# A two-layer graph network: bias split, self interaction, second-layer products and a widening moved

### Which function is being tuned?

```python
h = jnp.maximum(_layernorm(x), 0.0)
x = x + L0(h)      # edge messages + self interaction
h = jnp.maximum(_layernorm(x), 0.0)
x = x + L1(h)      # two SAGE layers
# L0: w = relu(edge_feat @ W1 + b1) @ W2 + b2 per edge (53125 edges), products with h[src],
#     segment_sum over dst; then the self interaction
out0 = out0 + SI_SCALE * (s @ si_w0)
out1 = out1 + SI_SCALE * jnp.einsum('nim,io->nom', v, si_w1)
# L1, twice: mean of x[src] over dst
agg = segment_sum(x[src], dst) / maximum(deg, 1)[:, None]
h   = relu(agg1 @ W1_l + b1 + x @ W1_r)
out = agg2 @ W2_l + b2 + h @ W2_r       # agg2 from h
```

### What does the change do?

Four things are moved or cut differently:

- In the prologue TensorE's waits for the edge weights and the bias rows stand behind the self-interaction products instead of ahead of them. VectorE scales `si` and splits the bias right after the spread of the bases, ahead of its work on the indices.
- The `sage2` products take the 64 columns that hold weights (128 before) and go in five portions of five blocks to banks 3 to 7; the semaphore counts portions.
- Phase 2 copies and splits each portion of h as it comes; the part for x is added afterwards, and the wait for it stands ahead of the batch sums.
- VectorE's widening of unit 0 is issued ahead of the turned sums (phase 1) and ahead of the portions (phase 2), instead of behind the split.

```diff
@@ -58,6 +58,7 @@
 PIECE = BLOCKS // PIECES
 BANKS = 3
 BEFORE = 12
+Y_BANK = 3
 BATCH = GROUPS - KEPT
 BATCH_TILES = BATCH * GROUP
 BATCHES = -(-GROUPS // BATCH)
@@ -718,7 +719,7 @@
                         last = nc.scalar.activation(h1_t[:, a:a + w], psum[:HID1, k, 0:w], ACT.Relu,
                                                     bias=sage1_b[:, 0:1])
                     last.then_inc(h1_ready, 1)
-                    act.wait_ge(y_ready, 1)
+                    act.wait_ge(y_ready, PIECES)
                     act.dma_start(tables[2].rearrange("(p b) f -> p b f", b=BLOCKS), h[:, :, :]
                                   ).then_inc(table_in[2], 16)
             act.wait_ge(out_ready, 1)
@@ -757,8 +758,6 @@
             n_pass = passes(pe)
             pe.wait_ge(par_in, PAR_IN)
             pe.wait_ge(filled, 1)
-            pe.wait_ge(w2_ready, 1)
-            pe.wait_ge(bias_in, 2 * PARTS * 16)
             pe.wait_ge(h_t_ready[0], 1)
             pe.wait_ge(spread_read, 1)
             pe.wait_ge(si_scaled, 1)
@@ -766,6 +765,8 @@
                 last = nc.tensor.matmul(psum[:TILE, SI_BANKS[b // 16], (b % 16) * FEAT:(b % 16 + 1) * FEAT],
                                         of_block(h_t, b), si[:, :], start=True, stop=True)
             last.then_inc(si_summed, 1)
+            pe.wait_ge(w2_ready, 1)
+            pe.wait_ge(bias_in, 2 * PARTS * 16)
             for ph in range(3):
                 def hidden(group):
 
@@ -871,6 +872,8 @@
                     def sum_batch(v, nb, ph=ph):
 
                         pe.wait_ge(batch_hot_ready[ph - 1], nb)
+                        if ph == 2:
+                            pe.wait_ge(y_left, 1)
                         for g in range(BATCH):
                             if g % 2 == 0:
                                 pe.wait_ge(batch_in[ph - 1][g // 2], nb * (2 * GROUP * 16))
@@ -898,11 +901,11 @@
                                              stop=True).then_inc(sage1_summed, 1)
                         pe.wait_ge(h1_ready, 1)
                         for b in range(BLOCKS):
-                            last = nc.tensor.matmul(psum[:TILE, b // 4, (b % 4) * 128:(b % 4 + 1) * 128],
-                                                    of_block(h1_t, b), sage2[:, :], start=True, stop=True)
-                            if b % 4 == 3 or b == BLOCKS - 1:
+                            at = b % PIECE * 2 * FEAT
+                            last = nc.tensor.matmul(psum[:TILE, Y_BANK + b // PIECE, at:at + 2 * FEAT],
+                                                    of_block(h1_t, b), sage2[:, 0:2 * FEAT], start=True, stop=True)
+                            if b % PIECE == PIECE - 1:
                                 last.then_inc(y_summed, 1)
-                        pe.wait_ge(y_left, 1)
                     else:
                         pe.wait_ge(late_added[1], (UNITS - BEFORE) * ADDS)
                         turn_sums(1)
@@ -976,6 +979,16 @@
             done(vec.tensor_scalar(span_f[:, :], span_f[:, :], ROUND, None, ALU.subtract))
             vec.tensor_copy(numbers[:, :], number_f)
             vec.tensor_copy(more_passes[:, :], span_f[:, :]).then_inc(span_ready, 1)
+            dve.wait_ge(par_in, PAR_IN)
+            vec.tensor_scalar(si[:, :], si[:, :], float(SI_SCALE), None, ALU.mult).then_inc(si_scaled, 1)
+            dve.wait_ge(w2_ready, 1)
+            for k in range(PARTS):
+                vec.tensor_copy(bias_parts[:, k, :], bias_left[:, :]).then_inc(bias_split, 1)
+                dve.wait_ge(bias_split, 2 * k + 1)
+                if k + 1 < PARTS:
+                    vec.tensor_tensor(bias_left[:, :], bias_left[:, :], bias_parts[:, k, :],
+                                      ALU.subtract).then_inc(bias_split, 1)
+                    dve.wait_ge(bias_split, 2 * k + 2)
             dve.wait_ge(graph_in, GRAPH_IN)
             vec.tensor_copy(src_f[:, :], src_all.bitcast(I32))
             done(vec.tensor_copy(dst_f[:, :], dst_raw[:, :]))
@@ -1001,8 +1014,6 @@
                 last = vec.scalar_tensor_tensor(key[:, :, a:z], rel0[:, FRONT:, a:z], float(w), key[:, :, a:z],
                                                 ALU.is_lt, ALU.mult)
             done(last)
-            dve.wait_ge(par_in, PAR_IN)
-            vec.tensor_scalar(si[:, :], si[:, :], float(SI_SCALE), None, ALU.mult).then_inc(si_scaled, 1)
             dve.wait_ge(filled, 1)
             n_pass = passes(dve)
             done(vec.tensor_tensor(steps1[:, :, :], base0[0:1, 2:1 + NQ, :].rearrange("o q g -> o g q"),
@@ -1012,14 +1023,6 @@
             done(vec.scalar_tensor_tensor(steps_f[:, :], steps1[:, :, 1], float(1 << (BITS + STEP_BITS)), steps_f[:, :],
                                           ALU.mult, ALU.add))
             done(vec.tensor_copy(steps_row[:, :], steps_f[:, :]))
-            dve.wait_ge(w2_ready, 1)
-            for k in range(PARTS):
-                vec.tensor_copy(bias_parts[:, k, :], bias_left[:, :]).then_inc(bias_split, 1)
-                dve.wait_ge(bias_split, 2 * k + 1)
-                if k + 1 < PARTS:
-                    vec.tensor_tensor(bias_left[:, :], bias_left[:, :], bias_parts[:, k, :],
-                                      ALU.subtract).then_inc(bias_split, 1)
-                    dve.wait_ge(bias_split, 2 * k + 2)
             dve.wait_ge(si_summed, 1)
             for k, (a, z) in enumerate(((0, 16), (16, BLOCKS))):
                 last = vec.tensor_tensor(x[:, a:z, :], x[:, a:z, :], psum[:TILE, SI_BANKS[k], 0:(z - a) * FEAT]
@@ -1142,6 +1145,11 @@
                     factor(group(1))
                 edge_hots(group(0), 2)
 
+            def widen_piece(u, k):
+
+                vec.tensor_copy(piece[2][:, :, :], adjacency[:, bass.ds(u * UNIT, UNIT), 2 * PIECE * CW:3 * PIECE * CW]
+                                ).then_inc(dve_pieces[k], 1)
+
             for ph in range(3):
                 if ph == 0:
                     done(vec.tensor_copy(base[:, :], base0[:, 0, :]))
@@ -1157,6 +1165,8 @@
 
                     over_groups(dve, n_pass, lead, messages, end, place_windows)
 
+                    dve.wait_ge(counts_kept, n_pass * (KEPT * NQ))
+                    widen_piece(0, 0)
                     for k in range(BLOCKS // TURNED):
                         a, z = k * TURNED, (k + 1) * TURNED
                         dve.wait_ge(sums_turned[0], k + 1)
@@ -1173,11 +1183,16 @@
                     layernorm_relu(1, xc, sq)
                     dve.wait_ge(h_ready[1], 1)
                 else:
+                    if ph == 2:
+                        widen_piece(0, 1)
                     top, mid, lowest = (parts[:, :, k * FEAT:(k + 1) * FEAT] for k in range(PARTS))
-                    if ph == 2:
-                        dve.wait_ge(y_ready, 1)
                     for p in range(PIECES):
                         a, z = p * PIECE, (p + 1) * PIECE
+                        if ph == 2:
+                            got = psum[:TILE, Y_BANK + p, 0:PIECE * 2 * FEAT].rearrange("p (b f) -> p b f", f=2 * FEAT)
+                            dve.wait_ge(y_summed, p + 1)
+                            vec.tensor_copy(h[:, a:z, :], got[:, :, 0:FEAT]).then_inc(y_ready, 1)
+                            dve.wait_ge(y_ready, p + 1)
                         done(vec.tensor_copy(top[:, a:z, :], h[:, a:z, :]))
                         done(vec.tensor_tensor(xc[:, a:z, :], h[:, a:z, :], top[:, a:z, :], ALU.subtract))
                         done(vec.tensor_copy(mid[:, a:z, :], xc[:, a:z, :]))
@@ -1188,8 +1203,7 @@
 
                         if again:
                             dve.wait_ge(applied[ph - 1], u * PIECES + (3 - PIECES))
-                        vec.tensor_copy(piece[2][:, :, :], adjacency[:, bass.ds(u * UNIT, UNIT), 2 * PIECE * CW:
-                                                                      3 * PIECE * CW]).then_inc(dve_pieces[ph - 1], 1)
+                        widen_piece(u, ph - 1)
 
                     def placed(at):
 
@@ -1227,8 +1241,12 @@
                         vec.tensor_tensor(to, to, windows[0:rows, g, off:off + w], ALU.add
                                           ).then_inc(sem_of[ph - 1], 1)
 
-                    dve.wait_ge(counts_kept, n_pass * (KEPT * NQ))
-                    widen(0, False)
+                    if ph == 2:
+                        for p in range(PIECES):
+                            a, z = p * PIECE, (p + 1) * PIECE
+                            got = psum[:TILE, Y_BANK + p, 0:PIECE * 2 * FEAT].rearrange("p (b f) -> p b f", f=2 * FEAT)
+                            last = vec.tensor_tensor(x[:, a:z, :], x[:, a:z, :], got[:, :, FEAT:2 * FEAT], ALU.add)
+                        last.then_inc(y_left, 1)
                     vec.tensor_copy(rel[:, :, :], rel0[:, :, :])
                     done(vec.tensor_copy(q_base[:, FRONT:, :], base0[0:1, 1:1 + NQ, :].rearrange("o q g -> o g q")))
                     dve.nop(nofuse=True).then_inc(batch_free[ph - 1], 1)
@@ -1320,16 +1338,6 @@
```

(10 more changed lines are left out.)

### What does the profiler show before the change?

One profiled execution on the slowest core, in us unless ns is written; L12 is line 12 of the kernel. 1 busy time (PEld: TensorE's weight loads), 2 busy tenths in 40 slices (PEclk: granted clock), 3 DMA queues, 4 the chain that ended last, 5 costly groups with the idle time before them and its releaser, 6 DMA issues.

```text
span 1053.0 us, 19183 instructions
## 1 busy us (share of the span) xinstructions
PE 651.4 (62%) x3836; PEld 412.8 (39%) x3837; DVE 755.4 (72%) x1962; ACT 588.1 (56%) x1440; POOL 541.3 (51%) x566
## 2 busy tenths in 40 slices
PE   2568778788777878777877845453542556453512
PEld 1434444444444444444444543232331434232402
DVE  6289999999999999999999976433323363334233
ACT  2068887878877887877885424544421265354200
POOL 2367777777777777777777714750000137600000
PEclk9588998988999898999898756666665666666665
DMA  3011111111111111111111102000000000000000
GB/s 105 13 28 26 27 25 24 24 25 24 25 25 21 25 24 24 25 24 25 25 26 27 22 2 69 14 12 0 0 1 1 1 21 14 13 0 0 2 0 16
DMA packets 27943, 21.12 MB, mean 20 GB/s; under 512 B 12490, under 2 KB 26965, under 8 KB 27800
## 3 DMA queue, kind: packets, MB, share of 16 engines
q0 software_dynamic: 16800, 8.64, 5.5%
q1 hardware_dynamic: 9724, 10.17, 3.9%
q10 hardware_dynamic: 1372, 1.82, 0.6%
HBM read 18.96 MB, written 1.61 MB: 20 GB/s over the span
## 4 chain that ended last, share of the span: by engine, by line
DVE 51%; issue 22%; DVEq 17%; PE 8%; DMA 1%; SPq 0%; ACT 0%; ACTq 0%
DVE column_hot L1123 9%; DVE prod L1089 9%; DVE acc L1227 8%; DVE prod L1087 6%; DVEq L1227 6%; DVEq L1201 4%; PE psum L865 3%; DVE piece L1191 2%; DVE msg L1099 2%; DVEq L1212 2%; DVE dprod L1061 2%; DVE prod L1085 2%; DVE acc L1054 1%; DVE factors L1070 1%; DVEq L1123 1%
## 5 line engine op out<-in xcount | busy, mean ns | idle before, releaser
L498 POOL DMA_INDIRECT gath<-table,src_slot x425 | 435.5, 1025 | 165.1 <-issue 125.3
L865 PE MATMUL psum<-piece,parts 125*128 125x260 bf16 x750 | 147.1, 381 | 187.0 <-DVE piece L1191 172.5
L1227 DVE TENSOR_TENSOR acc<-acc,psum 96x20 f32 (+3 forms) x510 | 85.8, 168 | 224.0 <-DVE acc L1227 127.5
L685 ACT CAST piece<-adjacency 128x1300 bf16 (+1 forms) x120 | 144.4, 1271 | 138.1 <-PE psum L865 137.9
L865 PEld LDWEIGHTS psum<-piece,parts 125*128 125x128 bf16 x750 | 97.6, 134 | 235.6 <-DVE piece L1191 172.0
L1099 DVE TENSOR_REDUCE msg<-prod 125x240 f32<-125x1920 f32 x85 | 181.7, 2138 | 1.0
L806 PE MATMUL psum<-column_hot,row_hot 125*128 125x500 bf16 (+1 forms) x375 | 123.9, 399 | 60.7 <-ACT adjacency L637 57.2
L637 ACT CAST adjacency<-psum 128x500 f32 (+3 forms) x225 | 114.2, 508 | 79.2 <-PE psum L806 79.2
L792 PE MATMUL psum<-w,hid 64*125 64x256 f32 x850 | 153.0, 398 | 0.0
L819 PE MATMUL psum<-hot,msg 125*96 125x48 f32 x850 | 95.3, 263 | 61.0 <-DVE acc L1054 36.4
L523 POOL DMA_INDIRECT batch_rows<-table,batch_src x100 | 94.4, 944 | 65.7 <-DVEq L1234 35.9
(11 more groups left out here) (147 smaller groups left out, 679.9 us busy)
## 6 DMA issues: line engine op xcount, KB each, us to landing
gath<-table,src_slot POOLq DMA_INDIRECT x425
ef<-in_ef_t_dram SPq DMA_DIRECT2D x85, 46.9 KB
ef<-in_ef_t_dram SPq DMA_DIRECT2D x85, 31.2 KB
batch_rows<-table,batch_src POOLq DMA_INDIRECT x100, 2.4
table<-h ACTq DMA_DIRECT2D x3, 390.6 KB
inv_deg<-inv_row SPq DMA_DIRECT2D x1, 1171.9 KB, 6.8
sh_all<-in_sh_dram SPq DMA_DIRECT2D x1, 830.1 KB
x<-in_x_dram SPq DMA_DIRECT2D x1, 390.6 KB
```

Of the source, the lines that this page charges most:

```text
L498: pool.indirect_dma_start(out=gath[r][:, t, :], out_offset=None, in_=tables[0], in_offset=bass.IndirectOffsetOnAxis(ap=src_slot[r][:, t:t ...
L685: nc.scalar.copy(piece[p][:, :, :], adjacency[:, bass.ds(u * UNIT, UNIT), p * PIECE * CW: (p + 1) * PIECE * CW]).then_inc(act_pieces[ph - ...
L865: last = nc.tensor.matmul(applied_ps[c], parts[:, p * PIECE + b, :], piece[p][0:TILE, :, b * CW:(b + 1) * CW], start=(p == 0 and b == 0), ...
L1227: vec.tensor_tensor(to, to, windows[0:rows, g, off:off + w], ALU.add).then_inc(sem_of[ph - 1], 1)
```

### How fast was the old version?

| what | value |
|---|---|
| median of 3 runs | 1057.4 us (1056.68 to 1057.84) |
| profiled execution | 1054.73 us, span 1053.0 us |
| VectorE busy | 755.4 us (72%) |
| TensorE busy | 651.4 us (62%) |
| ScalarE busy | 588.1 us (56%) |
| GpSimd busy | 541.3 us (51%) |
| chain of waits, by engine | VectorE 51%, issue 22%, VectorE's sequencer 17%, TensorE 8% |

### Did it help?

Change in run time: -1.5%.

The changed kernel takes 1040.91 us (median of 4 runs, 1039.63 to 1041.48) and the kernel before 1057.04 us in the same comparison (4 runs, 1056.56 to 1057.84): 16.1 us less, a ratio of 0.9845 with a 95% interval of 0.9828 to 0.9862. The two profiled executions differ by less, 1054.73 us before and 1041.48 us after; that of before was quicker than each of the timed runs of its kernel.

A forecast was written before the change was run, and what follows sets the result against it. VectorE was taken to set the pace of the long stages, so late stage starts count. Gains of about 10.4 us (prologue), 1.5 us (first seam) and 6.7 us (second seam) sum to 18.6 us: 1038.8 us, range 1034.5 to 1044.5.

The forecast's parts named there:

- Prologue: Start of the kernel: self-interaction products, freed of the bias wait, start near 28.8 us instead of 39.32; gain about 10.4 us.
- First seam: Between phases 0 and 1: the 1.50 us widening moves to where VectorE waits for the turned sums; gain about 1.5 us.
- Second seam: Between phases 1 and 2: copies and splits run under the next portion's products, widening before them; gain about 6.7 us.
- Columns: Second layer's products: columns do not set their pace, strided weight loads probably do; 64 columns save next to nothing.
- The rival: Main loop gives back the earlier start, VectorE's early bias wait delays the prologue; near 1061 us; slower given 0.02.

### Why was the prediction right, and which term was mis-sized?

The forecast was 1038.8 us with a range of 1034.5 to 1044.5; 1040.91 us was measured. It named the three places and their order of size, and one term was too large. The main cause of the outcome is the start of the self-interaction products in the prologue: they no longer wait for bias rows that they don't read and start at 28.86 us instead of 39.32. Some 9 to 10 of the 16.1 us come from there.

**Prologue, forecast 10.4 us.** The trace has the products start 10.46 us earlier (39.32 to 28.86 us) and VectorE's first reduction of products 9.7 us earlier (61.40 to 51.67 us). Most of the rest went to TensorE's first edge-network products: just before VectorE's first product the granted clock was 0.75 in the kernel before (57.0 to 58.7 us) and 0.50, the lower of the two levels (1.2 and 2.4 GHz), in the changed one (47.4 to 48.8 us). The forecast had allowed a few microseconds for the loop's start in its range; this is 0.6 us of it.

With only the prologue put back, the changed kernel takes 1051.13 us instead of 1040.91, so this part is worth 10.2 us, or 9.4 if the difference between the two comparisons is taken off, in which the kernel before took 1057.87 and 1057.04 us. That it was the wait, and not the order of VectorE's work for its own sake, is shown from both sides: with TensorE's wait alone moved the kernel took 1049.88 us, and with VectorE's bias split alone moved up it took 1048.10 us, against 1057.87 us. Either one lets the products start near 30.3 us. The forecast did not say that the two halves stand in for each other: 8.0 and 9.8 us were to be had by either alone.

**First seam, forecast 1.5 us.** Measured 1.42 us, from 27.87 to 26.45 us between VectorE's base update behind the loop and phase 1's first add. With the widening put back behind the split it was 27.85 us.

**Second seam, forecast 6.7 us.** This is the term that was mis-sized. From the first scaling of the sums to the first add the two traces give 4.8 us (35.17 to 30.34 us), but they differ by 0.5 us in the first layer's products, which the change leaves alone. From the second layer's first product to the first add it is 26.69 us before and 21.36 us after: the change is worth 5.3 us here. Other executions repeat both figures: 26.68 us twice with the old code, 21.35 us with the two seams changed and the prologue as before. With the widening of unit 0 put back behind the split it was 21.52 us, so all but 0.2 us of the gain belongs to the portions, with the part for x now behind them.

The forecast took ScalarE's fourth widened piece as what would end last and set the first add 2.1 us behind it (851.9 and 854 us). That piece came when it was expected, 17.8 us after the second layer's first product (four pieces of 1.19 us from 838.76 us; the forecast had 17.9). But the first add came 3.5 us behind it, and these 1.4 us are the error. The chain of waits of the changed kernel, in order of time (start us, us, what), shows what ended last instead (DVEq is VectorE's sequencer):

```profile
837.64 0.34 DVE h L1194
...
838.76 1.19 ACT piece L686
...
840.08 3.52 PE psum L866 x15
...
843.73 0.34 DVE piece L1150
...
844.38 0.30 DVEq L1215
...
845.00 0.30 DVEq L1215
...
845.62 0.30 DVEq L1215
...
846.22 0.31 DVEq L1215
...
847.04 0.18 DVE acc L1241
```

ScalarE's first piece releases TensorE; TensorE does three pieces, 15 matmuls in 3.52 us; only then may VectorE widen the next unit's piece, at 843.73 us. From there the first add is 3.31 us away, and most of that is VectorE's own sequencer, which reads the unit's five packed places one after another, 0.62 us apart. TensorE's sums did not hold it: the first unit has 25 products, 18 of them ran before 844 us, and TensorE ran 24 in the next 3 us. The same 3.3 us stood there before (857.41 to 860.72 us): it was a fixed piece of the path that the forecast did not name. No run issued these reads earlier, so what that would give back is not measured.

The Trainium skill's page "DMA: Bandwidth & Descriptors", section "Latency and other measured facts", gives a `tensor_load` a floor of about 600 ns. The trace agrees with it only in the spacing of 0.62 us: the load itself, `TENSOR_LOAD` in the trace, is recorded with 0.30 us, half the page's figure, and a register operation of 0.18 us and gaps fill the rest of the spacing. Here the measured 0.30 us stands.

**Columns, forecast next to nothing.** 12.04 us with 128 columns and 11.93 us with 64. The forecast put the pace down to the strided weight loads, as a probability, and took the rows that it compared for the same low clock. The changed kernel's trace has a contiguous load of the same shape to set beside the strided one, at either clock (timeline; the granted clock was 0.50, the level of 1.2 GHz, in the first row, and 1.00, that of 2.4 GHz, in the second):

```profile
45.25 0.55 PEld L793 LDWEIGHTS psum<-w,hid 64*125 64x125 f32 x4
...
50.14 0.30 PEld L793 LDWEIGHTS psum<-w,hid 64*125 64x125 f32 x4
...
825.68 11.74 PEld L905 LDWEIGHTS psum<-sage,h_t 64*125 64x125 f32 x50 [1.04 <-ACT h_t L719]
```

Four contiguous loads of 64 x 125 f32 were 0.55 us at the lower clock, 0.14 each, and 0.30 us at the upper. Fifty with a step of 25 floats were 11.74 us, 0.235 each, and they fill the stretch of the products. The clock did not change their pace: the stretch began at a granted clock of 1.00, where nine loads took 2.17 us, and went on at 0.50, where 38 took 8.96 us, 0.24 us each both times. So the equal pace of the compared rows does not rest on an equal clock. The Trainium skill's page "SBUF — State Buffer", section "Door 1: The DMA port swizzle", says that consecutive accesses which each go to a new 16-byte line pay a penalty; a step of 100 bytes is such an access, and the two rows agree. No run here changed the step alone, so that the step is the reason stays argued; that neither the columns nor the clock set the pace is measured.

**The sum.** 9.9 us up to VectorE's first product (58.68 to 48.79 us), 1.4 and 5.3 us at the seams make 16.6 us, where 18.6 were forecast; the medians show 16.1. A fit as close as this is partly luck: between single executions the main loop varies by up to 3.6 us and the first layer's products by 1.5 us. The lower end of the range, 1034.5 us, is 2 us below what a second seam of 9 us gives with the other two terms.

**The rival, slower by a main loop that gives the early start back** because GpSimd's gathers lose their head start. The two traces alone seemed to bear out a small give-back, with 550.3 us of loop before and 552.5 after. With the prologue put back the loop starts at 61.70 us, as late as before, and still takes 553.1 us. In that late loop VectorE waits 2.4 us for gathers, and in the changed kernel's for none. So neither the loop's length nor the gathers go with the start, and of the 9.9 us that VectorE gains at its first product the medians find 9.4 to 10.2 again at the end.

### What carries over to other kernels?

Write beside each wait what the next instruction really reads; a wait that guards a later instruction belongs behind everything that can run without it, and the start is then the latest of the inputs that are left. Two fixes of the same wait do not add up, so the second is worth only the distance to the next input. When work is cut into portions to overlap, follow the chain to the first useful instruction of the next stage, with the register reads on it, before taking the whole of the hidden time as gain.

### What did the runs show that was not expected?

The same loop over 85 groups took between 550.3 and 553.9 us in six single executions whose loops issue the same instructions, so a difference of 2 us between two profiles of this kernel as a whole says nothing on a change. A stretch bounded by its own rows says much more: the seam between phases 0 and 1 took 27.85 to 27.87 us in the four executions without the early widening, and 26.45 us in both with it.

VectorE's waits in the loop on TensorE's edge-network products and on gathers come after 560 us only, and they follow the order of the loops' lengths: 0.4, 0.7, 1.3, 1.3, 2.4 and 2.4 us for 550.3, 551.1, 551.8, 552.5, 553.1 and 553.9 us. The rest is, but for about 1 us of short gaps, VectorE's own busy time, 548.8 to 550.5 us. Why either varies was not settled.

With the second layer's old code, the stretch from the first scaling of the sums to the first add of phase 2 took 35.17 us in the kernel before, 36.69 with TensorE's wait alone moved and 36.55 with the bias split alone moved up. The difference lies in the first layer's products, in whose midst the clock rises: they took 6.86, 8.39 and 8.25 us at a mean granted clock of 0.79, 0.64 and 0.66.
